# One LayerNorm subtraction moved behind the output projection's adds, and W2 loaded and multiplied in four quarters

## The chip, the cores and the metric

The kernel runs on all 8 cores of one Trainium2 chip, the same program on each, with 8,192 tokens of the batch per core and no traffic between cores. The metric is the device time in microseconds (us) of the slowest core. The engines are TensorE (PE in the profile; its weight loads are PEld), VectorE (DVE), ScalarE (ACT), GpSimd (POOL) and SyncE (SP); the last two only issue DMAs here.

## The reference, cut to what matters

```python
x = x + attn(layernorm(x))          # d = 1024
x = x + ffn(layernorm(x))

def attn(x):                        # chunks of 32 tokens
    Q = x @ W_q.T; K = x @ W_k.T; V = x @ W_v.T
    S = einsum('bncd,bnkd->bnck', Qc, Kc) * mask      # decay ** distance, causal
    O = einsum('bnck,bnkd->bncd', S, Vc)
    return (sigmoid(x @ W_g.T) * O) @ W_o.T + x

def ffn(x):
    h = gelu(x @ ternary(W1).T + b1)                  # 1024 -> 4096
    return h @ ternary(W2).T + b2                     # 4096 -> 1024
# ternary(w): scale = mean|w|; clip(round(w / scale), -1, 1)
```

## The kernel before

Tokens lie along the free dimension, features on the 128 partitions. The work goes in sub-tiles of 512 tokens, 16 of them (`i` from 0 to 15). Phase 1 runs the attention of all 16 sub-tiles and writes `xmid` to memory; a barrier follows; phase 2 runs the feed-forward part of all 16. Each engine executes its instructions strictly in the order in which the program was written (`P.op` appends to the list of its engine and derives semaphore waits from the names that an operation reads and writes). One semaphore counts each engine's operations, so a wait for a VectorE result is a wait for that place in VectorE's order.

**Phase 1, one sub-tile.** `xf += xns` on VectorE (L405); Q, K, gate and V projections on TensorE (L418 and L444, 64 matmuls of 512 columns each), copied out by ScalarE; `ln_a(i+2)`, the statistics of the sub-tile after the next (VectorE square L348, TensorE sums over features into the banks `psm` and `stsq` at L339, small rows on VectorE and ScalarE); the scores (L458), their mask multiply `sm` on VectorE (L463); the products with V (L477) with eight gate multiplies on VectorE (L482); then `ln_c(i+2)`, one large VectorE subtraction `sq = xbs - psm` over 4096 elements per partition (L367); then the output projection: for each of 8 output chunks `do`, 8 matmuls (L492) into the bank `psp[do % 2]` and one VectorE add into `xf` (L496); then `ln_d(i+2)`, the multiply by the reciprocal deviation (L372). `ln_c` and `ln_d` stand under `if i + 2 < nsub`, so sub-tiles 14 and 15 have neither. `ln_b` is empty.

Since there are two `psp` banks, the matmuls of chunk 2 wait until the add of chunk 0 has emptied its bank.

After that, GpSimd issues the store of `xmid` (L503), SyncE the load of `xf` for `i+2` (L329), and 18 steps of a list `psteps` follow. The list quantizes W1 and W2 in 64 tiles: a first pass sums absolute values (VectorE L266, L269; loads on GpSimd L260); `theta_chain` turns the sums into thresholds with two small matmuls (L281, L286) that wait for VectorE; a second pass makes ternary tiles (VectorE L303, L306; loads L296 and stores L309 on GpSimd, in one queue). The first pass fills the gaps after sub-tiles 0 to 6 and the first two steps of the gap after sub-tile 7; the thresholds follow there, and the second pass fills the rest of that gap and those after sub-tiles 8 to 14. A ternary store waits for the landing of the store before it, because both write `w1q` (or `w2q`). VectorE reaches L405 and L348 of the next sub-tile only behind these steps.

**Phase 2.** SyncE issues, in this order, `xb2` of sub-tile 0, W1 group 0, `xb2` of sub-tile 1, W1 group 1, and all of `w2s` (8 MB, L552). For every sub-tile, 4 groups of 64 matmuls against W1 (L617, 8 per accumulation), gelu on ScalarE (L621), then 8 chunks of 32 matmuls against `w2s` (L641), an add on VectorE (L645) and a store. A W1 group is loaded again for each sub-tile into one of two buffers, as soon as TensorE has left it.

Of the kernel before, what the change touches and what calls it, by code (L numbers as in the profile page):

```python
# [11 lines left out]
D = 1024  # L12
DC = 8
FF = 4096
FC = 32
# [89 lines left out]
def build_core_program(nsub=16, debug=False):  # L105
# [27 lines left out]
    w2q = nc.dram_tensor("w2q", [FF, D], BF16, kind=ikind)  # L133
# [3 lines left out]
    with stk:  # L137
        sems = {}
        for s in ("st", "sv", "ss", "sg",
                  "yc", "yx0", "yx1", "yb0", "yb1", "yg0", "yg1", "yw2", "yo", "ydbg",  # L140
                  "gw0", "gw1", "gw2", "gw3", "gw4", "gb0", "gb1",
                  "gs0", "gs1", "gs2", "gt0", "gt1", "gm0", "gm1", "gdbg"):
            sems[s] = stk.enter_context(nc.semaphore(s))
# [27 lines left out]
        P = Prog(nc, sems)  # L171
# [5 lines left out]
        def bc3(ps, nch):  # L177
            return bass.AP(ps, 0, [[SUB, 128], [0, nch], [1, SUB]])
# [7 lines left out]
        for _r in ("b1s", "b2s", "ldec", "cdiff", "cind"):  # L186
# [7 lines left out]
             reads=["ldec"], writes=["thr"])  # L194
        P.op("s", lambda e: e.activation(thr[0:1, 1:2], thr[0:1, 0:1], AF.Ln, bias=0.0, scale=1.0),
             reads=["thr"], writes=["thr"])
        P.op("t", lambda e: e.matmul(psm[:, 0:1], ones1f[:], thr[0:1, 1:2], start=True, stop=True),
             reads=["thr", "ones1f"], writes=["psm"])
        P.op("v", lambda e: e.tensor_copy(lncol[:], psm[:, 0:1]), reads=["psm"], writes=["lncol"])
        P.op("v", lambda e: e.tensor_scalar(mask[:], cdiff[:], lncol[:], None, ALU.mult),  # L200
             reads=["cdiff", "lncol"], writes=["mask"])
        P.op("s", lambda e: e.activation(cdiff[:], mask[:], AF.Exp, bias=0.0, scale=1.0),
             reads=["mask"], writes=["cdiff"])
        P.op("v", lambda e: e.tensor_tensor(mask[:], cdiff[:], cind[:], ALU.mult),
             reads=["cdiff", "cind"], writes=["mask"])


        with contextlib.ExitStack() as p1:
# [29 lines left out]
            for wi, (nm, dt_) in enumerate((("wq", wq_t), ("wk", wk_t), ("wg", wg_t),  # L238
                                            ("wv", wv_t), ("wo", wo_t))):
                ap = bass.AP(dt_, 0, [[D, 128], [128 * D, DC], [1, D]])  # L240
                P.op("g", lambda e, s=ws[nm], ap=ap: e.dma_start(s[:], ap),
                     writes=[nm], dma=True, dma_sem=f"gw{wi}")
# [100 lines left out]
            def bc3sb(t_):  # L343
                return bass.AP(t_, 0, [[SUB, 128], [0, DC], [1, SUB]])
# [17 lines left out]
            def ln_b(j):  # L362
                pass

            def ln_c(j):
                xbj, xbr = xbs[j % 2], f"xbs{j % 2}"
                P.op("v", lambda e, xbj=xbj: e.tensor_tensor(sq[:], xbj[:], bc3(psm, DC), ALU.subtract),  # L367
                     reads=[xbr, "psm"], writes=["sq"])

            def ln_d(j):  # L370
                xnj, xnr = xns[j % 2], f"xns{j % 2}"
                P.op("v", lambda e, xnj=xnj: e.tensor_tensor(xnj[:], sq[:], bc3sb(rows_c), ALU.mult),  # L372
                     reads=["sq", "rows_c"], writes=[xnr])
# [21 lines left out]
            for i in range(nsub):  # L395
# [7 lines left out]
                if debug and i == 0:  # L403
                    dump_fm("dxn", xn, xnr)
                P.op("v", lambda e, xfb=xfb, xn=xn: e.tensor_tensor(xfb[:], xfb[:], xn[:], ALU.add),  # L405
                     reads=[xnr, xfr], writes=[xfr])
# [30 lines left out]
                for grp in range(4):  # L437
                    for half in range(2):
                        pb = psp[half]
                        pbr = f"psp{half}"  # L440
                        def mmv(e, grp=grp, half=half, pb=pb, xn=xn):
# [9 lines left out]
                            reads=[pbr], writes=["vs"])  # L451
                if i + 2 < nsub:
                    ln_a(i + 2)
                def mms(e):
# [10 lines left out]
                    reads=["pss", "mask"], writes=["sm"])  # L465
# [6 lines left out]
                for dc in range(DC):  # L472
                    pb, pbr = obanks[dc % 4]
                    def mmo(e, dc=dc, pb=pb):
# [7 lines left out]
                    P.op("v", lambda e, dc=dc, pb=pb: e.tensor_tensor(  # L482
                        qs[:, dc, :], pb[:], gs_[:, dc, :], ALU.mult),
                        reads=[pbr, "gs"], writes=[f"qs{dc}"])
                if i + 2 < nsub:
                    ln_b(i + 2)
                    ln_c(i + 2)
                for do in range(DC):
                    pb = psp[do % 2]
                    pbr = f"psp{do % 2}"  # L490
                    for kc in range(DC):
# [3 lines left out]
                            reads=[f"qs{kc}", "wo"], writes=[pbr])  # L495
                    P.op("v", lambda e, do=do, pb=pb, xfb=xfb: e.tensor_tensor(  # L496
                        xfb[:, do, :], pb[:], xfb[:, do, :], ALU.add),
                        reads=[pbr, xfr], writes=[xfr])
                if i + 2 < nsub:
                    ln_d(i + 2)  # L500
                if debug and i == 0:
                    dump_fm("dgo", qs, "qs0")
                P.op("g", lambda e, i=i, xfb=xfb: e.dma_start(xmid_ap(i), xfb[:]),  # L503
                     reads=[xfr], writes=[f"xm{i}"], dma=True, dma_sem=f"gm{i % 2}")
# [8 lines left out]
            fence = []  # L513
# [9 lines left out]
        with contextlib.ExitStack() as p2:  # L523
            w2s = p2.enter_context(nc.sbuf_tensor("w2s", [128, FC, D], BF16))
# [4 lines left out]
            hs = p2.enter_context(nc.sbuf_tensor("hs", [128, FC, SUB], BF16))  # L529
# [4 lines left out]
            def load_w1g(gix):  # L534
                tb = gix % 2
                ap = bass.AP(w1q, (gix % 4) * D * 1024, [[1024, 128], [128 * 1024, DC], [1, 1024]])
                P.op("y", lambda e, tb=tb, ap=ap: e.dma_start(w1g[tb][:], ap),
                     reads=["w1q"], writes=[f"w1g{tb}"], dma=True, dma_sem=f"yg{tb}", extra_deps=fence)
# [10 lines left out]
            if nsub > 1:  # L549
                load_xb2(1)  # L550
            load_w1g(1)
            P.op("y", lambda e: e.dma_start(  # L552
                w2s[:], bass.AP(w2q, 0, [[D, 128], [128 * D, FC], [1, D]])),
                reads=["w2q"], writes=["w2s"], dma=True, dma_sem="yw2", extra_deps=fence)

            def ln2_square(xbuf, xres):
                P.op("v", lambda e, xbuf=xbuf: e.tensor_tensor(sq2[:], xbuf[:], xbuf[:], ALU.mult),
                     reads=[xres], writes=["sq2"])

            def ln2_stats(xbuf, xres):  # L560
                P.op("t", lambda e, xbuf=xbuf: mmst(e, xbuf, psm), reads=[xres, "oneM"], writes=["psm"])
                P.op("t", lambda e: mmst(e, sq2, stsq), reads=["sq2", "oneM"], writes=["stsq"])
# [5 lines left out]
            def ln2_rows_v():  # L568
                P.op("s", lambda e: e.activation(rows_b[:], psm[:], AF.Square, bias=0.0, scale=1.0),
                     reads=["psm"], writes=["rows_b"])  # L570
                P.op("v", lambda e: e.scalar_tensor_tensor(rows_c[:], stsq[:], 0.0, rows_b[:],  # L571
                                                           ALU.add, ALU.subtract),
                     reads=["stsq", "rows_b"], writes=["rows_c"])
# [24 lines left out]
            for i in range(nsub):  # L598
                buf = i % 2
                xb2b = xb2[buf]  # L600
                xb2r = f"xb2{buf}"
                nxt = i + 1 < nsub
                nbuf = (i + 1) % 2
                if nxt:
                    ln2_square(xb2[nbuf], f"xb2{nbuf}")
                for fg in range(4):
                    gix = i * 4 + fg
                    wb = w1g[gix % 2]
                    wbr = f"w1g{gix % 2}"
                    for fcol in range(8):  # L610
                        fc = fg * 8 + fcol
                        pb = psp[fcol % 2]
                        pbr = f"psp{fcol % 2}"
                        def mmw1(e, wb=wb, fcol=fcol, pb=pb):
                            last = None
                            for kc in range(DC):
                                last = e.matmul(pb[:], wb[:, kc, fcol * 128:(fcol + 1) * 128],  # L617
                                                xn2[:, kc, :], start=(kc == 0), stop=(kc == DC - 1))
                            return last
                        P.op("t", mmw1, reads=["xn2", wbr], writes=[pbr])  # L620
                        P.op("s", lambda e, fc=fc, pb=pb: e.activation(  # L621
                            hs[:, fc, :], pb[:], AF.Gelu, bias=b1s[:, fc:fc + 1], scale=1.0),
                            reads=[pbr, "b1s"], writes=["hs"])
                    if gix + 2 < nsub * 4:
                        load_w1g(gix + 2)
                    if nxt:
                        if fg == 0:
                            ln2_stats(xb2[nbuf], f"xb2{nbuf}")
                            ln2_rows_v()
                        elif fg == 2:  # L630
                            ln2_m_sub(xb2[nbuf], f"xb2{nbuf}")
                        elif fg == 3:
                            ln2_rstd_s()
                            ln2_r_mul()
                for do in range(DC):
                    pb = pso[do % 2]
                    pbr = f"pso{do % 2}"
                    def mmw2(e, do=do, pb=pb):
                        last = None
                        for fc in range(FC):  # L640
                            last = e.matmul(pb[:], w2s[:, fc, do * 128:(do + 1) * 128],  # L641
                                            hs[:, fc, :], start=(fc == 0), stop=(fc == FC - 1))
                        return last
                    P.op("t", mmw2, reads=["hs", "w2s"], writes=[pbr])
                    P.op("v", lambda e, do=do, pb=pb, xb2b=xb2b: e.scalar_tensor_tensor(  # L645
                        outst[:, do, :], pb[:], b2s[:, do:do + 1], xb2b[:, do, :], ALU.add, ALU.add),
                        reads=[pbr, "b2s", xb2r], writes=["outst"])
                if i + 2 < nsub:
                    load_xb2(i + 2)
                P.op("y", lambda e, i=i: e.dma_start(out_ap(i), outst[:]),  # L650
                     reads=["outst"], writes=[f"out{i}"], dma=True, dma_sem="yo")

            for s in ("yo", "yb0", "yb1", "yg0", "yg1", "yw2"):
                P.raw_wait("y", s, P.cnt[s])
            replay("p2")
    return nc
# [44 lines left out]
```

How the kernel before makes its waits and increments, by code:

```python
    def _wait(self, eng, ev):  # L40
        sem_name, val = ev
        if val <= 0:
            return
        assert val <= self.cnt[sem_name], (sem_name, val, self.cnt[sem_name])
        lw = self.last_wait[eng]
        if lw.get(sem_name, 0) >= val:
            return
        lw[sem_name] = val
        h = self.sems[sem_name]
        self.items[self.phase][eng].append(lambda e, h=h, v=val: e.wait_ge(h, v))
# [30 lines left out]
        def item(e, fn=fn, h=h, amt=amt):  # L81
            last = fn(e)
            last.then_inc(h, amt)
```

## Time and profile before

| | us |
|---|---|
| time, median of 2 runs (3318.87 and 3324.8) | 3321.84 |
| time of the profiled execution | 3316.74 |
| its span on the slowest core (core 3) | 3315.2 |
| spans of the 8 cores | 3296.8 to 3315.2 |
| TensorE busy | 3100.1 (94%) |
| VectorE busy | 865.6 (26%) |
| ScalarE busy | 794.1 (24%) |
| GpSimd busy | 138.4 (4%) |

The profile is of core 3. Phase 1 takes its first 1416 us or so, phase 2 starts its loads at 1429 us. The busy time of TensorE says how full it is, not how fast its clock is: the profile lists the granted clock apart from it, as a share of full speed.

### The profile page before, as it was taken

How to read it: one execution, taken by the hardware profiler on the slowest of the kernel's cores; microseconds unless marked ns; L12 is line 12 of the kernel's file. 1: busy time of each engine (PE TensorE's matmuls, PEld its weight loads, DVE VectorE, ACT ScalarE, POOL GpSimd, SP SyncE). 2: the span in 40 equal slices, each digit the busy share in tenths (PEclk: the TensorE clock that was granted, in tenths of full speed). 3: DMA queues.
4: the chain of work that ended last, by engine and by line, in shares of the span. 5: the costliest groups of instructions: out<-in, count | busy, mean ns of one | idle time of the engine just before them, and what ended most of it. 6: DMA issues, size and time to landing. Idle time of an engine off the chain costs nothing.

```text
span 3315.2 us, 36369 instructions; the slowest of 8 cores (3296.8 to 3315.2 us)
## 1 busy us (share of the span) xinstructions
PE 3100.1 (94%) x14854; PEld 1412.6 (43%) x14854; DVE 865.6 (26%) x812; ACT 794.1 (24%) x1186; POOL 138.4 (4%) x233
## 2 busy tenths in 40 slices
PE   3999999989999999959999999999999999999998
PEld 1444444444444444424444444444444444444443
DVE  2244444444554454220111111111111111111100
ACT  1222222222222222211321231132123113212310
POOL 0000000001111111000000000000000000000000
PEclk7999999999999999979999999999999999999999
DMA  9544444445555544171422342243224224322420
GB/s 171 77 111 108 108 103 110 104 106 121 137 137 137 137 124 124 36 224 68 140 95 85 101 136 68 76 140 102 83 95 140 68 74 138 111 79 91 140 76 26
DMA packets 183364, 356.92 MB, mean 108 GB/s; under 512 B 5794, under 2 KB 55202, under 8 KB 183202
## 3 DMA queue, kind: packets, MB, share of 16 engines
q1 hardware_dynamic: 121170, 226.65, 22.2%
q0 software_dynamic: 62032, 127.94, 17.5%
q8 instruction: 122, 2.00, 0.2%
q14 instruction: 40, 0.33, 0.0%
HBM read 314.72 MB, written 67.11 MB: 115 GB/s over the span
## 4 chain that ended last, share of the span: by engine, by line
PE 54%; ACT 1%; DMA 1%; DVE 0%; issue 0%; ACTq 0%; SPq 0%; DVEq 0%
PE pso L641 27%; PE psp L617 26%; PE psm L339 1%; PE stsq L339 1%; ACT hs L621 1%; DMA w1g<-w1q 1%; ACT L621 1%; DMA xb<-xmid 0%; DVE sq L586 0%; DVE xn L590 0%; DVE outst L645 0%; DVE rows_c L571 0%; ACTq L50 0%; SPq L50 0%; DVEq L50 0%
## 5 line engine op out<-in xcount | busy, mean ns | idle before, releaser
L617 PE MATMUL psp<-xn,w1g 128*128 128x512 bf16 x4096 | 894.0, 380 | 18.0 <-DVE xn L590 7.8
L641 PE MATMUL pso<-hs,w2s 128*128 128x512 bf16 x4096 | 886.6, 379 | 15.4 <-ACT hs L621 15.4
L617 PEld LDWEIGHTS psp<-xn,w1g 128*128 128x128 bf16 x4096 | 400.0, 98 | 507.1 <-issue 29.3
L641 PEld LDWEIGHTS pso<-hs,w2s 128*128 128x128 bf16 x4096 | 399.6, 98 | 502.4 <-issue 22.8
L621 ACT ACTIVATE hs<-psp,b1s 128x512 bf16<-128x512 f32 x512 | 350.2, 687 | 537.9 <-PE psp L617 537.8
L645 DVE SCALAR_TENSOR_TENSOR outst<-pso,b2s,xb 128x512 f32<-128x512 f32 x128 | 96.1, 751 | 782.9 <-PE pso L641 782.9
L492 PE MATMUL psp<-qs,wos 128*128 128x512 bf16 x1024 | 244.4, 394 | 44.9 <-DVE xf L496 39.6
L418 PE MATMUL psp<-xns,wqs 128*128 128x512 bf16 x1024 | 228.1, 384 | 21.5 <-DMA wqs<-wq_t 21.5
L418 PE MATMUL psp<-xns,wgs 128*128 128x512 bf16 x1024 | 226.0, 379 | 5.9 <-ACT gs_ L424 5.9
L444 PE MATMUL psp<-wvs,xns 128*128 128x512 bf16 x1024 | 223.6, 379 | 0.0
L418 PE MATMUL psp<-xns,wks 128*128 128x512 bf16 x1024 | 223.6, 379 | 0.0
L621 ACT ACT_TABLE_LOAD x16 | 20.5, 1283 | 828.3 <-PE psp L617 828.3
L428 ACT CAST qs<-psp 128x512 bf16<-128x512 f32 x128 | 75.0, 586 | 503.4 <-PE psp L418 498.8
L590 DVE TENSOR_TENSOR xn<-sq,rows_c 128x4096 bf16<-128x4096 bf16 x16 | 36.7, 2292 | 605.2 <-ACT rows_c L578 605.1
L492 PEld LDWEIGHTS psp<-qs,wos 128*128 128x128 bf16 x1024 | 100.5, 101 | 181.8 <-issue 83.1
L418 PEld LDWEIGHTS psp<-xns,wqs 128*128 128x128 bf16 x1024 | 101.2, 99 | 145.7 <-issue 28.0
L418 PEld LDWEIGHTS psp<-xns,wgs 128*128 128x128 bf16 x1024 | 99.1, 98 | 130.1 <-issue 12.8
L418 PEld LDWEIGHTS psp<-xns,wks 128*128 128x128 bf16 x1024 | 100.3, 98 | 120.7
L444 PEld LDWEIGHTS psp<-wvs,xns 128*128 128x128 bf16 x1024 | 100.1, 98 | 120.9
L496 DVE TENSOR_TENSOR xf<-psp,xf 128x512 f32<-128x512 f32 x128 | 88.4, 691 | 123.0 <-PE psp L492 121.5
L266 DVE TENSOR_REDUCE pcol<-stg 128x1 f32<-128x1024 f32 x64 | 78.0, 1219 | 155.3 <-DMA stg<-w_t 151.9
L449 ACT CAST vs<-psp 128x512 bf16<-128x512 f32 x128 | 75.0, 586 | 145.8 <-PE psp L444 145.8
(76 smaller groups left out, 1316.0 us busy)
## 6 DMA issues: line engine op xcount, KB each, us to landing
w1g<-w1q SPq DMA_DIRECT2D x64, 2048.0 KB, 9.6
stg<-w_t POOLq DMA_DIRECT2D x128, 512.0 KB, 7.7
xf<-x_t SPq DMA_DIRECT2D x16, 2048.0 KB, 20.0
out_t<-outst SPq DMA_DIRECT2D x16, 2048.0 KB, 12.5
xbs<-x_t POOLq DMA_DIRECT2D x16, 1024.0 KB, 12.5
xmid<-xf POOLq DMA_DIRECT2D x16, 1024.0 KB, 8.6
xb<-xmid SPq DMA_DIRECT2D x16, 1024.0 KB, 7.3
w1q<-wt POOLq DMA_DIRECT2D x32, 256.0 KB, 2.6
```

The source lines that it names most:

```text
L266: P.op("v", lambda e, tb=tb: e.tensor_reduce(pcol[:], stg[tb][:], AX.X, ALU.add, apply_absolute_value=True), reads=[f"stg{tb}"], writes=[" ...
L339: last = e.matmul(dst[:], oneM[:], src_[:, kc, :], start=(kc == 0), stop=(kc == DC - 1))
L418: last = e.matmul(pb[:], wsb[:, kc, do * 128:(do + 1) * 128], xn[:, kc, :], start=(kc == 0), stop=(kc == DC - 1))
L428: P.op("s", lambda e, do=do, pb=pb, dst=dst: e.copy(dst[:, do, :], pb[:]), reads=[pbr], writes=wr)
L444: last = e.matmul(pb[:], xn[:, kc, grp * 128:(grp + 1) * 128], ws["wv"][:, kc, half * 512:(half + 1) * 512], start=(kc == 0), stop=(kc == ...
L449: P.op("s", lambda e, grp=grp, half=half, pb=pb: e.copy(vs[:, grp, half * 512:(half + 1) * 512], pb[:]), reads=[pbr], writes=["vs"])
L492: P.op("t", lambda e, do=do, kc=kc, pb=pb: e.matmul(pb[:], ws["wo"][:, kc, do * 128:(do + 1) * 128], qs[:, kc, :], start=(kc == 0), stop=( ...
L496: P.op("v", lambda e, do=do, pb=pb, xfb=xfb: e.tensor_tensor(xfb[:, do, :], pb[:], xfb[:, do, :], ALU.add), reads=[pbr, xfr], writes=[xfr])
L617: last = e.matmul(pb[:], wb[:, kc, fcol * 128:(fcol + 1) * 128], xn2[:, kc, :], start=(kc == 0), stop=(kc == DC - 1))
L621: P.op("s", lambda e, fc=fc, pb=pb: e.activation(hs[:, fc, :], pb[:], AF.Gelu, bias=b1s[:, fc:fc + 1], scale=1.0), reads=[pbr, "b1s"], wri ...
L641: last = e.matmul(pb[:], w2s[:, fc, do * 128:(do + 1) * 128], hs[:, fc, :], start=(fc == 0), stop=(fc == FC - 1))
L645: P.op("v", lambda e, do=do, pb=pb, xb2b=xb2b: e.scalar_tensor_tensor(outst[:, do, :], pb[:], b2s[:, do:do + 1], xb2b[:, do, :], ALU.add, ...
```

## The change

In phase 1 the call of `ln_c(i + 2)` moves from ahead of the output projection to behind its eight adds, directly ahead of `ln_d(i + 2)`; the call of the empty `ln_b` goes. The instructions and their number stay the same. In phase 2 the one load of `w2s` becomes four loads of 2 MB, each with a name and a semaphore of its own, and each accumulation of 32 matmuls is issued as four operations of 8, each of which increments TensorE's semaphore and reads only its own quarter.

```diff
-                if i + 2 < nsub:
-                    ln_b(i + 2)
-                    ln_c(i + 2)
                 for do in range(DC):
                     ...
                     P.op("v", lambda e, do=do, pb=pb, xfb=xfb: e.tensor_tensor(
                         xfb[:, do, :], pb[:], xfb[:, do, :], ALU.add), ...
                 if i + 2 < nsub:
+                    ln_c(i + 2)
                     ln_d(i + 2)
...
-            P.op("y", lambda e: e.dma_start(
-                w2s[:], bass.AP(w2q, 0, [[D, 128], [128 * D, FC], [1, D]])),
-                reads=["w2q"], writes=["w2s"], dma=True, dma_sem="yw2", extra_deps=fence)
+            for qrt in range(4):
+                ap = bass.AP(w2q, qrt * 8 * 128 * D, [[D, 128], [128 * D, 8], [1, D]])
+                P.op("y", lambda e, qrt=qrt, ap=ap: e.dma_start(w2s[:, qrt * 8:(qrt + 1) * 8, :], ap),
+                     reads=["w2q"], writes=[f"w2s{qrt}"], dma=True,
+                     dma_sem="yw2" + "abcd"[qrt], extra_deps=fence)
...
-                    def mmw2(e, do=do, pb=pb):
-                        last = None
-                        for fc in range(FC):
-                            last = e.matmul(pb[:], w2s[:, fc, do * 128:(do + 1) * 128],
-                                            hs[:, fc, :], start=(fc == 0), stop=(fc == FC - 1))
-                        return last
-                    P.op("t", mmw2, reads=["hs", "w2s"], writes=[pbr])
+                    for qrt in range(4):
+                        def mmw2(e, do=do, pb=pb, qrt=qrt):
+                            last = None
+                            for fc in range(qrt * 8, (qrt + 1) * 8):
+                                last = e.matmul(pb[:], w2s[:, fc, do * 128:(do + 1) * 128],
+                                                hs[:, fc, :], start=(fc == 0), stop=(fc == FC - 1))
+                            return last
+                        P.op("t", mmw2, reads=["hs", f"w2s{qrt}"], writes=[pbr])
```

## Rows read from the trace of the kernel before

**Rows 1.** Page, part 1: engine, busy us (share of the span), instructions.
```profile
PE 3100.1 (94%) x14854; PEld 1412.6 (43%) x14854; DVE 865.6 (26%) x812; ACT 794.1 (24%) x1186; POOL 138.4 (4%) x233
```

**Rows 2.** Waits of TensorE, core 3: us in total, times, longest us.
```profile
PE psp L492 <- DVE xf L496: 39.6, 14, 2.8
...
PE psm L281 <- DVE pacc L269: 6.2, 1, 6.2
...
PE stsq L339 <- DVE sq L348: 5.3, 3, 2.9
...
PE psp L617 <- DMA w1g<-w1q: 3.0, 1, 3.0
```

**Rows 3.** Timeline of VectorE, sub-tiles 6 and 7: start us, us, instruction, [idle before].
```profile
634.42 0.69 DVE L463 TENSOR_TENSOR sm<-pss,mask 128x512 bf16<-128x512 f32 x1 [1.09 <-PE pss L458]
...
658.08 0.69 DVE L496 TENSOR_TENSOR xf<-psp,xf 128x512 f32<-128x512 f32 x1 [1.03 <-PE psp L492]
...
719.05 0.69 DVE L463 TENSOR_TENSOR sm<-pss,mask 128x512 bf16<-128x512 f32 x1 [1.10 <-PE pss L458]
...
725.18 4.41 DVE L367 TENSOR_TENSOR sq<-xbs,psm 128x4096 bf16<-128x4096 bf16 x1
...
741.03 0.69 DVE L496 TENSOR_TENSOR xf<-psp,xf 128x512 f32<-128x512 f32 x1 [1.04 <-PE psp L492]
```

**Rows 4.** Timeline of VectorE, sub-tile 14, which has no ln_c.
```profile
1319.39 0.69 DVE L463 TENSOR_TENSOR sm<-pss,mask 128x512 bf16<-128x512 f32 x1 [2.84 <-PE pss L458]
...
1338.38 0.69 DVE L496 TENSOR_TENSOR xf<-psp,xf 128x512 f32<-128x512 f32 x1 [1.03 <-PE psp L492]
```

**Rows 5.** Windows over output projections: engines busy us (instructions), PEclk, DMA share, GB/s.
```profile
219.00:237.00 18.00, 14.84 (x60) 6.06 (x59) 10.65 (x12) 0.00 (x0) 0.00 (x0) 0.91 0.00 1
...
1242.00:1260.00 18.00, 14.67 (x61) 6.08 (x62) 10.80 (x12) 0.00 (x0) 0.00 (x0) 0.91 0.00 0
1323.00:1341.00 18.00, 17.45 (x85) 7.81 (x83) 9.95 (x15) 0.59 (x1) 1.39 (x2) 1.00 0.00 1
```

**Rows 6.** Timeline of TensorE at the thresholds, and the window behind them (columns of Rows 5).
```profile
747.05 0.19 PE L281 MATMUL psm<-pacc,onecol 128*1 128x2 f32 x2 [6.19 <-DVE pacc L269]
...
748.00:760.00 12.00, 12.00 (x47) 5.12 (x48) 4.31 (x6) 2.93 (x5) 1.39 (x3) 0.83 0.90 204
```

**Rows 7.** Timelines of VectorE and TensorE, sub-tile 7, first pass over the weights.
```profile
699.83 2.28 DVE L348 TENSOR_TENSOR sq<-xbs 128x4096 bf16<-128x4096 bf16 x1
...
715.27 1.89 PE L339 MATMUL stsq<-sq,oneM 128*128 128x512 bf16 x8
```

**Rows 8.** Timelines from sub-tile 10 to 11, second pass: GpSimd, SyncE, VectorE, TensorE.
```profile
1009.44 0.54 POOL L296 DMA_DIRECT2D stg<-w_t  x1
...
1031.47 0.55 POOL L309 DMA_DIRECT2D w1q<-wt  x1 [11.45 <-DMA w1q<-wt]
...
1014.42 0.37 SPq L329 DMA_DIRECT2D xf<-x_t  x1
...
1016.26 0.75 DVE L303 TENSOR_SCALAR wt<-stg,nthr_col 128x1024 bf16<-128x1024 f32 x1 [7.95 <-DMA stg<-w_t]
...
1032.76 0.75 DVE L303 TENSOR_SCALAR wt<-stg,nthr_col 128x1024 bf16<-128x1024 f32 x1 [12.30 <-DMA stg<-w_t]
...
1061.16 2.29 DVE L348 TENSOR_TENSOR sq<-xbs 128x4096 bf16<-128x4096 bf16 x1
...
1063.59 3.16 PE L339 MATMUL stsq<-sq,oneM 128*128 128x512 bf16 x8 [2.87 <-DVE sq L348]
```

**Rows 9.** Page, part 6: DMA issues, count, KB each, median us from issue to landing.
```profile
w1g<-w1q SPq DMA_DIRECT2D x64, 2048.0 KB, 9.6
...
w2s<-w2q SPq DMA_DIRECT2D x1, 8192.0 KB, 41.6
```

**Rows 10.** Chain that ended last, a sub-tile of phase 2: start us, us, what.
```profile
1592.78 41.45 PE psp L617 x192
...
1635.15 55.41 PE pso L641 x256
```

More of the change, by code:

```diff
@@ L139, in build_core_program @@
         for s in ("st", "sv", "ss", "sg",
-                  "yc", "yx0", "yx1", "yb0", "yb1", "yg0", "yg1", "yw2", "yo", "ydbg",
+                  "yc", "yx0", "yx1", "yb0", "yb1", "yg0", "yg1",
+                  "yw2a", "yw2b", "yw2c", "yw2d", "yo", "ydbg",
                   "gw0", "gw1", "gw2", "gw3", "gw4", "gb0", "gb1",
@@ L651, in build_core_program @@
                      reads=["outst"], writes=[f"out{i}"], dma=True, dma_sem="yo")
-            for s in ("yo", "yb0", "yb1", "yg0", "yg1", "yw2"):
+            for s in ("yo", "yb0", "yb1", "yg0", "yg1", "yw2a", "yw2b", "yw2c", "yw2d"):
                 P.raw_wait("y", s, P.cnt[s])
```

## The prediction

> **What bounds the kernel now.** I read the engine totals first. TensorE is busy for 94% of the span, and the next engine for 26% [rows 1]. So TensorE sets the time nearly everywhere, and only two things can move the time: its idle time and its clock. I therefore went to the waits of TensorE next. The largest repeated one is L492 waiting for the add L496: 39.6 us in 14 waits of up to 2.8 us [rows 2]. Fourteen is the number of sub-tiles that have an `ln_c`. The timeline of VectorE shows how the wait arises: the 4.41 us subtraction L367 starts at 725.18 in sub-tile 7, right behind the last gate multiply and ahead of the first add [rows 3]. TensorE fills both `psp` banks in the meantime and then stands. Last I looked at the clock in windows over the output projections. In eight of the fourteen sub-tiles with an `ln_c` the window has a granted clock of 0.91 of full speed (the first and the last of the eight are shown, the other six read the same), in the six others and in both sub-tiles without `ln_c` it is 1.00 [rows 5].
>
> **The move of `ln_c`, gain.** The kernel itself holds the case without it: sub-tile 14 has no `ln_c`. From the start of the mask multiply to the start of the last add it takes 1338.38 - 1319.39 = 18.99 us there [rows 4]. Sub-tile 7 takes 741.03 - 719.05 = 21.98 us and sub-tile 6 takes 658.08 - 634.42 = 23.66 us, with the same work on TensorE [rows 3]. The first difference, 2.99 us, is the wait with its edges. The further 1.68 us of sub-tile 6 is the clock: 18 us at 0.91 are worth 1.62 us less work than at 1.00 [rows 5]. So the stall costs 14 x 2.99 = 41.9 us, and what the clock loses behind it costs 8 x 1.68 = 13.4 us. After the change the first add can start once chunk 0 is done, while TensorE works on chunk 1 for 1.7 us (8 matmuls at 55.41 / 256 = 0.216 us [rows 10]). The add takes 0.69 us [rows 3], so the bank is free in time. I take the whole 2.99 us, and the whole 1.68 us too, since no window without the stall shows a lowered clock. Together: 55.3 us.
>
> **Where the stall goes.** The subtraction isn't gone. It now stands behind the last add, with `ln_d` and all the weight steps behind it. So relative to TensorE, VectorE is 4.4 us later in each gap. Four places could feel that.
>
> - First pass (gaps after sub-tiles 0 to 6). The first reader is the sum of squares in `ln_a`. In sub-tile 7 the square ends at 702.11 and TensorE takes it up at 715.27 [rows 7], 13 us of cover. 4.4 us fit in; cost 0.
> - Thresholds. L281 stands in TensorE's queue ahead of the next projection and waits for VectorE's sums: 6.19 us idle [rows 6]. All of VectorE ahead of it is dense, so the 4.4 us go straight onto this wait, once: cost 4.4 us. The clock is already 0.83 over the 12 us behind that wait [rows 6], about 2 us of work lost (12 x 0.17); the longer wait may prolong it, 0 to 2 us more. I take 0, because most of that loss is paid already.
> - Second pass. Here there's no cover. From sub-tile 10 to 11 the square ends at 1063.45 and TensorE waited 2.87 us for it [rows 8]; three of the six statistics that follow a second-pass gap waited, 5.3 us in all [rows 2]. What decides is whether the 4.4 us travel down the chain. Behind the first ternary tile, VectorE stands idle for 7.95 us for a load that GpSimd issues before that tile's store, and behind the third for 12.30 us more [rows 8]. The first idle stretch takes up 4.4 us. What moves is the store of the first tile and the load queued behind it on GpSimd, from 1009.44 to about 1013.8, still ahead of SyncE's load of `xf` at 1014.42 [rows 8]. The third tile can then be late, but its store waits for another DMA until 1031.47 in any case [rows 8], some 11 us behind the tile. So I take 0. From the other side, if all of it came through, it would be 4.4 us in each of six sub-tiles, 26 us.
> - `xbs`, `psm` and `sq` are next written in the following sub-tile, behind all of this, and the store of `xmid` and the load of `xf` don't wait for `ln_c`. Cost 0.
>
> **W2 in four quarters.** Before, TensorE never waited for `w2s` in the list of waits; the one DMA wait at that place is 3.0 us for a W1 group [rows 2]. So a finer wait on W2 gains nothing. `w2s` lands 41.6 us after issue; four loads of 2 MB at the 9.6 us of a W1 group, one behind the other, would be 38.4 us [rows 9]. The bytes and the order on the queue are the same, so the W1 group queued behind lands about when it did: 0, with 3 us either way, the size of the wait itself. The 384 additional semaphore steps of TensorE (16 x 8 chunks x 3) I price by two runs in phase 2: groups of 8 take 41.45 / 192 = 0.2159 us for each matmul, groups of 32 take 55.41 / 256 = 0.2164 us [rows 10]. The shorter groups are not dearer. Cost 0.
>
> The Trainium skill, page "DMA: Bandwidth & Descriptors", section "Anatomy of one DMA — SWDGE (gpsimd) path", fits a fixed 2.0 us for every DMA beside its bytes. If that applied to each quarter on this queue, the W1 load behind them would be 6 us later and the sum would lose 6 us. No row here shows a load cut up.
>
> **Sum.** 41.9 + 13.4 - 4.4 = 50.9 us. The profiled execution took 3316.7 us, so it would take 3265.8 us. The median of the runs shown stands 5.1 us above that execution; taken off the median, the sum gives 3270.9 us. I forecast 3270 us.
>
> **The rivals.**
>
> - *The clock still falls.* The stall goes, but the short waits around the mask and gate multiplies stay, and they could be enough to lower the clock in eight of fourteen sub-tiles. Against it: both sub-tiles without `ln_c` have the same short waits and 1.00 [rows 5]. For it: two windows are few, when six with the stall also read 1.00. Then 41.9 - 4.4 = 37.5 us, giving 3284 us. The Trainium skill has a rule in this direction, in "TensorE: Matmul & The Clock Gate", section "A second HAM failure mode: psum-queue depth-cycling": frequent short idle times between groups of matmuls can make the clock go back and forth, with no long stall needed. By that rule the dips would stay.
> - *The wait moves to the statistics.* Shifting the first store and the second load into the time of the `xf` load delays the whole second-pass chain. For it: there's no cover [rows 2, 8]. Against it: the two idle stretches. With all 4.4 us in six sub-tiles and a lowered clock behind each such wait (3.16 us for the eight matmuls where 1.89 us is usual [rows 7, 8], so 1.3 us) this costs up to 34 us and leaves 17 us: 3305 us. With half of the delay it costs 21 us: 3291 us.
> - *Slower.* The four-way split of the accumulations costs TensorE something at each of the 384 added group ends. From 50.9 / 384 = 0.13 us each the gain is gone. At 0.3 us each, 115 us, the result is 3386 us. The equal pace of short and long groups [rows 10] speaks against any such price.
> - *No effect.* Something else holds chunk 2 (the bank of chunk 0 for another reason), and the time stays at 3322 us. Sub-tile 14 speaks against it [rows 4].
>
> **How the numbers follow.** Forecast as summed, own range 3259 to 3277 us: 0.68. Its lower end is reached if the 5.3 us of waits at the statistics and the 3 us at the W1 group happen to close as well, its upper end with 2 us at the thresholds and 3 us at the W1 group. Clock still falls: 0.12. Wait moves to the statistics: 0.14, about half of it below 3291 us. No effect: 0.03. Slower: 0.03. The range from 3259 to 3291 us holds the first two and half of the third, some 0.86. Within 2%, about what a measurement of this kernel can tell from no change, means 3255 to 3388 us: all of the cases but the far ends, 0.95. Faster by over 2% needs another 15 us that I find nowhere: 0.04. Slower by over 2%: 0.01.
>
> **What would show it.** The wait of L492 for L496 (39.6 us) should be gone from TensorE's list; the windows over the output projections should read 1.00 throughout; mask multiply to last add should be 19.0 us in all sixteen sub-tiles; the wait of L281 should be 10.6 us. If the dips stay, those windows still read 0.91. If the wait moves, the row of `stsq` waiting for L348 grows from 5.3 us towards 20 us or more. In phase 2 a chunk should still take 6.9 us (55.41 / 8) and the wait for the W1 group should stay near 3 us. I'm wrong above all if the second-pass chain is bound by the load or the store that the change makes later, which the timeline doesn't settle.

## The result and the profile after

The changed kernel takes 0.985 of the time before (95% interval 0.982 to 0.988). The profiled execution took 3261.05 us, against 3316.74 us before, 55.7 us less; its span is 3259.5 us on the slowest core, core 7. The median over all eleven runs is 3367.24 us (before, over ten runs, 3381.58 us), because in about half of the executions of either kernel the cores of one die have a lower granted clock (0.82 to 0.96 instead of 0.98 or 0.99 in the changed kernel), and the ratio leaves those out. The five timed runs that remain have a median of 3268.1 us, against 3318.9 us for the five of the kernel before: 50.7 us less.

The engine totals and the costliest groups of the page after (columns as in [rows 1]; for a group: busy us, mean ns of one, idle time before):

```profile
span 3259.5 us, 36404 instructions; the slowest of 8 cores (3246.9 to 3259.5 us)
PE 3083.3 (95%) x14854; PEld 1411.1 (43%) x14854; DVE 868.7 (27%) x812; ACT 794.0 (24%) x1186; POOL 138.7 (4%) x233
...
L643 PE MATMUL pso<-hs,w2s 128*128 128x512 bf16 x4096 | 886.6, 379 | 15.4 <-ACT hs L622 15.4
...
L490 PE MATMUL psp<-qs,wos 128*128 128x512 bf16 x1024 | 228.7, 379 | 5.4 <-DVE qs L483 3.5
```

L490 is the output projection (L492 before), L643 the multiplication with W2 (L641 before). TensorE is bound as before. The output projection has no idle time for the adds any more, and the mean of its matmuls is 379 ns, that of L643, where the kernel before had 394 ns. The waits of TensorE, core 7, in the columns of [rows 2]:

```profile
PE psm L282 <- DVE pacc L270: 10.7, 1, 10.7
...
PE stsq L340 <- DVE sq L349: 4.4, 2, 4.1
...
PE psp L618 <- DMA w1g<-w1q: 2.2, 1, 2.2
```

The first row of [rows 2], 39.6 us for L496, has no successor. In exchange the threshold matmul waits 10.7 us instead of 6.2 us. The timeline of VectorE in sub-tile 6 of the changed kernel, from the mask multiply (L464) to `ln_c` (L368), answers to [rows 3]:

```profile
610.27 0.69 DVE L464 TENSOR_TENSOR sm<-pss,mask 128x512 bf16<-128x512 f32 x1 [1.09 <-PE pss L459]
...
617.17 0.69 DVE L494 TENSOR_TENSOR xf<-psp,xf 128x512 f32<-128x512 f32 x1 [0.70 <-PE psp L490]
...
629.26 0.69 DVE L494 TENSOR_TENSOR xf<-psp,xf 128x512 f32<-128x512 f32 x1 [1.03 <-PE psp L490]
629.87 4.41 DVE L368 TENSOR_TENSOR sq<-xbs,psm 128x4096 bf16<-128x4096 bf16 x1
```

Now VectorE waits for TensorE ahead of the first add, and not the other way round. From mask multiply to last add it takes 629.26 - 610.27 = 18.99 us, exactly the figure of sub-tile 14 in [rows 4]. It is the same within 0.02 us in all sixteen sub-tiles on all eight cores. A window over an output projection (columns of [rows 5]) reads 1.00 in the clock column where eight of fourteen read 0.91; the second row is the window over the wait for the thresholds:

```profile
214.00:232.00 18.00, 17.45 (x86) 7.83 (x84) 10.06 (x14) 0.59 (x1) 1.33 (x2) 1.00 0.00 1
...
710.00:731.00 21.00, 10.83 (x38) 4.65 (x39) 9.68 (x9) 1.82 (x4) 1.99 (x3) 0.67 0.77 165
```

**Where the time came from, on one core.** The two pages are of different cores, so I compare core 3 with core 3 (3315.2 and 3257.2 us, 58.0 us less). From the mask multiply of sub-tile 0 to that of sub-tile 15 it takes 1395.35 - 131.68 = 1263.7 us before and 1337.37 - 128.57 = 1208.8 us after: 54.9 us less. The other 3.1 us lie in the start: the mask multiply of sub-tile 0 already comes 3.1 us earlier. The 54.9 us split up as follows:

| part | forecast | measured on core 3 |
|---|---|---|
| stall and lowered clock, sub-tiles 0 to 13 | -55.3 | -55.2 |
| threshold matmul and the clock behind it | +4.4 | +5.2 |
| waits at the statistics in the second pass | 0 | -5.2 |
| from sub-tile 14 to 15 (cause open) | 0 | +0.35 |

The waits at the statistics differ between executions and cores. The same split on each of the eight cores gives, as a mean, -55.7, +4.6, -0.6 and +0.35 us, together -51.3 us, where the forecast had -50.9; the -5.2 us and a part of the +5.2 us belong to core 3 alone. By core, the third part lies between -5.2 and +4.7 us.

### The profile page after: what moved, and what is told of

It reads as the page before. It is cut to its first block, busy times and chain, and to the rows that moved or that the text cites. A ratio compares the mean times of both kernels' runs of the same rounds, so it can differ in the third digit from the quotient of the medians.

```text
span 3259.5 us, 36404 instructions; the slowest of 8 cores (3246.9 to 3259.5 us)
## 1 busy us (share of the span) xinstructions
PE 3083.3 (95%) x14854; PEld 1411.1 (43%) x14854; DVE 868.7 (27%) x812; ACT 794.0 (24%) x1186; POOL 138.7 (4%) x233
## 4 chain that ended last, share of the span: by engine, by line
PE 55%; ACT 1%; DMA 1%; issue 0%; DVE 0%; ACTq 0%; SPq 0%; DVEq 0%
PE pso L643 27%; PE psp L618 26%; PE psm L340 1%; PE stsq L340 1%; ACT hs L622 1%; ACT L622 1%; DMA w1g<-w1q 1%; DMA xb<-xmid 0%; DVE sq L587 0%; DVE xn L591 0%; ACT L570 0%; DVE outst L647 0%; DVE rows_c L572 0%; ACT rows_b L570 0%; ACTq L50 0%
## 5 line engine op out<-in xcount | busy, mean ns | idle before, releaser
L643 PE MATMUL pso<-hs,w2s 128*128 128x512 bf16 x4096 | 886.6, 379 | 15.4 <-ACT hs L622 15.4
L643 PEld LDWEIGHTS pso<-hs,w2s 128*128 128x128 bf16 x4096 | 399.6, 98 | 502.4 <-issue 22.8
L490 PE MATMUL psp<-qs,wos 128*128 128x512 bf16 x1024 | 228.7, 379 | 5.4 <-DVE qs L483 3.5
L490 PEld LDWEIGHTS psp<-qs,wos 128*128 128x128 bf16 x1024 | 98.3, 98 | 128.8 <-issue 19.2
L429 ACT CAST ks<-psp 128x512 bf16<-128x512 f32 x128 | 75.0, 586 | 145.5 <-PE psp L419 145.5
## 6 DMA issues: line engine op xcount, KB each, us to landing
out_t<-outst SPq DMA_DIRECT2D x16, 2048.0 KB, 14.2
```

Of the source, the lines that this page charges most:

```text
L429: P.op("s", lambda e, do=do, pb=pb, dst=dst: e.copy(dst[:, do, :], pb[:]), reads=[pbr], writes=wr)
L490: P.op("t", lambda e, do=do, kc=kc, pb=pb: e.matmul(pb[:], ws["wo"][:, kc, do * 128:(do + 1) * 128], qs[:, kc, :], start=(kc == 0), stop=( ...
```

## The experiments

My theory is the one of the forecast: all of the gain is the stall of the output projection and the clock behind it, W2 in quarters does nothing, and the subtraction moved behind costs something only at the thresholds. The rivals are that the W2 quarters carry part of it, that the clock falls for another reason, and that the delay travels through the second pass.

**One part alone, `e1_move_only`.** The kernel before with only this edit:

```diff
-                    ln_b(i + 2)
-                    ln_c(i + 2)          # ahead of the output projection
...
+                    ln_c(i + 2)          # behind its adds
                     ln_d(i + 2)
```

> The kernel before with ln_c moved behind the adds and nothing of the W2 change. Theory (the whole effect is the stall of L492 and the clock behind it): all of the gain is here, 51 us less than before (ratio about 0.985), mask multiply to last add 19.0 us in every sub-tile, the threshold matmul waits 10.7 us, the W2 load is issued in one piece of about 5 us. Rival (the W2 quarters carry a part of the gain): a ratio clearly above 0.985.

Measured: ratio 0.984 (0.9826 to 0.9855), profiled execution 3268.8 us. Mask multiply to last add is 19.0 us everywhere and the threshold matmul waits 10.7 us. The ratio is that of the whole change within the intervals, so the move is the whole effect as far as these runs resolve it.

**The other part alone, `e2_w2_only`.** The kernel before with the four loads and the four-way split of the accumulations, `ln_c` at its old place:

```diff
-            P.op("y", ... w2s[:] <- w2q, writes=["w2s"], dma_sem="yw2")
+            for qrt in range(4):
+                P.op("y", ... w2s[:, qrt * 8:(qrt + 1) * 8, :] <- w2q, writes=[f"w2s{qrt}"])
...
+                    for qrt in range(4):     # 8 matmuls each, one operation each
```

> The kernel before with W2 in four quarters and nothing of the move. Theory: the same time as before within 3 us (ratio 1.000), the list of TensorE's waits keeps its 39.6 us for L496, SyncE is held for some 27 us by the four issues where one took 4.8 us, and the wait for the third W1 group stays at 2 to 4 us. Rival: SyncE comes free too late for the third W1 group, which adds up to 6 us; or the 384 added semaphore steps cost something, which would show as more than 55.41 us for the 256 matmuls of a sub-tile.

Measured: ratio 0.9992 (0.9972 to 1.0012). TensorE's waits, and SyncE's timeline at the start of phase 2 (start us, us held):

```profile
PE psp L492 <- DVE xf L496: 39.6, 14, 2.8
...
PE psp L619 <- DMA w1g<-w1q: 2.1, 1, 2.1
```

```profile
1441.53 25.96 SPq L554 DMA_DIRECT2D w2s<-w2q  x4
1468.58 49.13 SPq L537 DMA_DIRECT2D w1g<-w1q  x4
```

The stall is there in full. The 256 matmuls of a sub-tile take 55.41 us as in [rows 10]; the 384 added group ends cost nothing. But one thing did change: the four issues hold SyncE for 26 us, where the one issue held it for 4.8 us. SyncE came free at 1467.5 us, and the next W1 group could be issued at 1468.6 us, when TensorE left its buffer. In the changed kernel the two lie even closer:

```profile
1388.22 26.86 SPq L553 DMA_DIRECT2D w2s<-w2q  x4
1415.45 47.56 SPq L536 DMA_DIRECT2D w1g<-w1q  x4
```

The last quarter is through at 1388.22 + 26.86 = 1415.08 us and the issue comes at 1415.45 us. So this edit was free by less than half a microsecond there, and on core 1 of the same execution it wasn't quite: SyncE came free at 1411.31 us, 0.3 us after TensorE had left the buffer. The wait for that W1 group, taken over all eight cores, is 2.6, 3.1 and 2.9 us in the three kernels with quarters and 3.5 to 5.6 us in the seven without; the quarters seem to help it by 1 or 2 us. That is within what the wait differs by from core to core (0.3 to 6.2 us in `e2_w2_only`), and the time doesn't show it.

**Another cure for the stall, `e3_four_banks`.** `ln_c` stays ahead, and the projection gets more banks:

```diff
+                wbanks = [(psp[0], "psp0"), (psp[1], "psp1"), (pso[0], "pso0"), (pso[1], "pso1")]
                 for do in range(DC):
-                    pb = psp[do % 2]
-                    pbr = f"psp{do % 2}"
+                    pb, pbr = wbanks[do % 4]
```

> The kernel before, ln_c at its old place, but the output projection cycles over four banks (psp0, psp1, pso0, pso1) instead of two. Theory (TensorE stood only because both psp banks were full): the stall and the lowered clock go as with the move, 55 us, and the threshold matmul still waits 6.2 us, not 10.7, so it is 4 to 6 us faster than the move: ratio about 0.983. Rival (VectorE's order matters beyond the banks): the gates or adds are late somewhere else and some of the 39.6 us stays.

Measured: ratio 0.9857 (0.981 to 0.9904), profiled execution 3260.4 us. VectorE in sub-tile 7, and the threshold matmul:

```profile
698.02 4.41 DVE L367 TENSOR_TENSOR sq<-xbs,psm 128x4096 bf16<-128x4096 bf16 x1
702.35 1.48 DVE L496 TENSOR_TENSOR xf<-psp,xf 128x512 f32<-128x512 f32 x2
703.94 1.49 DVE L496 TENSOR_TENSOR xf<-pso,xf 128x512 f32<-128x512 f32 x2
```

```profile
716.91 0.19 PE L281 MATMUL psm<-pacc,onecol 128*1 128x2 f32 x2 [6.19 <-DVE pacc L269]
```

The adds are 4.4 us late as before, four of them in a row, and TensorE doesn't stand: a sub-tile takes 79.96 us from mask multiply to mask multiply, the same as with the move. So it was the two banks that made VectorE's order matter. The sub-tile with the thresholds is 88.9 to 89.6 us long by core, against 93.3 to 94.9 us in the changed kernel, so this cure is about 5 us better there. The ratio's interval is too wide to show 5 us; by the time alone it isn't settled.

**More delay behind the adds, `e4_twice_behind`.** The changed kernel with a second subtraction of the same size:

```diff
                     P.op("v", ... xnj = xbj - psm ...)      # ln_extra, result overwritten by ln_d
+                    ln_extra(i + 2)
                     ln_c(i + 2)
                     ln_d(i + 2)
```

> The changed kernel with one more subtraction of the size of ln_c ahead of ln_c, behind the adds (its result is overwritten). VectorE is 4.4 us later in every gap once more. Theory (the second pass over the weights is bound by its DMAs, with about 3 to 8 us of idle VectorE ahead of its second tile): the threshold wait grows by 4.3 us to 15 us, the waits for the statistics stay under some 10 us, together 5 to 12 us more than the changed kernel. Rival (the delay travels down the chain): 4.4 us in each of six sub-tiles, 26 us more, with a lowered clock behind each.

Measured, in a single execution: a span of 3273.7 us on the slowest core, 14.2 us more than the changed kernel; the median core has 10 us more, where I expected 5 to 12 us. TensorE's waits on core 7, and VectorE behind `ln_d` in a gap of the second pass:

```profile
PE psm L282 <- DVE pacc L270: 15.1, 1, 15.1
...
PE stsq L340 <- DVE sq L349: 9.6, 4, 3.5
```

```profile
987.50 0.75 DVE L304 TENSOR_SCALAR wt<-stg,nthr_col 128x1024 bf16<-128x1024 f32 x1
...
989.55 0.75 DVE L304 TENSOR_SCALAR wt<-stg,nthr_col 128x1024 bf16<-128x1024 f32 x1
...
999.33 0.83 DVE L304 TENSOR_SCALAR wt<-stg,nthr_col 128x1024 bf16<-128x1024 f32 x1 [7.63 <-DMA stg<-w_t]
```

The threshold wait grew by another 4.3 us, as forecast. In the gap, the idle time ahead of the second tile is used up (0 here, 7.95 us in [rows 8]) but 7.6 us stand ahead of the third. The waits at the statistics, as a mean over the eight cores, are 6.2 us, against 1.2 us in the changed kernel and 1.6 us before (2.0 us in `e1_move_only` and 2.8 us in `e2_w2_only`, also one with the delay and one without). So 4.4 us of delay cost nothing that these waits can show, and 8.7 us begin to come through, but only 5 us in six sub-tiles and not 26. This also says what the row "-5.2" in the table is: core 3 had 5.3 us of such waits before and 1.7 us after, while the mean over the cores hardly moved (1.6 and 1.2 us). It's luck of that core, not an effect of the change.

**A longer stall, `e5_twice_ahead`.** The kernel before with the same additional subtraction ahead of `ln_c`, both ahead of the projection:

```diff
-                    ln_b(i + 2)
+                    ln_extra(i + 2)
                     ln_c(i + 2)
```

> The kernel before with one more subtraction of the size of ln_c ahead of ln_c, both ahead of the output projection (its result is overwritten). Theory: the wait of L492 for the adds grows by 4.3 us in each of 14 sub-tiles, from 2.8 to 7.2 us, and the clock is lowered behind it in more than eight of them, since the longer idle time is what lowers it: 60 to 75 us more than before. Rival (the clock falls for another reason, the short matmuls and waits ahead of the projection): still seven to nine of fourteen, 60 us more.

Measured, in a single execution: 3392.6 us, 75.9 us more than the profiled execution of the kernel before and 68.9 us more than the median of its seven comparable runs of the same round (3323.7 us). The wait, and three of the fourteen windows over the projections (core 0):

```profile
PE psp L498 <- DVE xf L502: 100.2, 14, 7.2
```

```profile
135.00:153.00 18.00, 10.24 (x40) 3.90 (x39) 13.27 (x10) 0.00 (x0) 0.00 (x0) 0.81 0.00 0
...
1045.00:1063.00 18.00, 10.24 (x38) 3.74 (x37) 13.31 (x10) 0.00 (x0) 0.00 (x0) 0.72 0.00 0
...
1314.00:1332.00 18.00, 10.29 (x41) 4.12 (x43) 13.74 (x11) 0.00 (x0) 0.00 (x0) 0.81 0.00 0
```

A standstill of 7.2 us lowers the clock every time: thirteen windows read 0.81 and one 0.72. Of the 75.9 us, 14 x 4.33 = 60.6 us are the longer waits. On core 0 the fourteen stretches from mask multiply to last add are 25.5 us longer than standstill and work explain, against 13.5 us in the eight stretches of the kernel before: 12 us more for the clock. The range that I gave, 60 to 75 us, holds one of the two differences and is just missed by the other, and the clock fell in all fourteen.

**A shorter stall, `e6_half_ahead`.** The kernel before with the subtraction cut in two halves of 2048 elements:

```diff
-                    ln_b(i + 2)
-                    ln_c(i + 2)
+                    ln_c_half(i + 2, 0)      # chunks 0 to 3, ahead of the projection
...
+                    ln_c_half(i + 2, 1)      # chunks 4 to 7, behind the adds
                     ln_d(i + 2)
```

> The kernel before with ln_c cut in two: half of it (2.2 us) ahead of the output projection, half behind the adds. The stall of L492 shrinks from 2.8 to some 0.6 us. Theory (it is the long stall that lowers the clock): no sub-tile with a lowered clock, 14 x 0.6 = 9 us slower than the move alone, ratio about 0.987. Rival (any standstill there is enough): half of the sub-tiles still show 0.91 over the projection, 13 us more, ratio about 0.991.

Measured: ratio 0.9866 (0.9842 to 0.989). The wait and the first window (core 7):

```profile
PE psp L497 <- DVE xf L501: 9.7, 14, 0.7
```

```profile
137.00:155.00 18.00, 16.65 (x81) 7.41 (x82) 11.31 (x15) 0.00 (x0) 0.17 (x1) 1.00 0.00 0
```

Fourteen standstills of 0.7 us, and all fourteen windows read 1.00. Mask multiply to last add is 0.85 us longer than without any stall in all 112 cases (14 sub-tiles, 8 cores), with no second value. So the lowered clock needs the long standstill: at 0.7 us never, at 2.8 us in 66 of 112 cases of the kernel before (7 to 9 of fourteen by core), at 7.2 us always.

**A better version, first step, `e7_banks_thresholds`.** Four banks, and the last two weight sums are taken between the adds of sub-tile 7:

```diff
                         reads=[pbr, xfr], writes=[xfr])
+                    if i == 7 and do in (4, 6):
+                        pq.pop(0)()          # the last two sums
+                if i == 7:
+                    pq.pop(0)()              # theta_chain, ahead of ln_d
                 if i + 2 < nsub:
                     ln_d(i + 2)
```

> The kernel of the four banks, and in sub-tile 7 the two last weight sums are taken between the adds and the thresholds right behind the last add, ahead of ln_d. Theory: the wait of the threshold matmul goes from 6.2 us to under 1.5 us and the clock behind it isn't lowered (about 2 us more): 62 us less than before, ratio about 0.981, some 11 us less than the changed kernel. Rival (the second pass over the weights then comes too late for sub-tile 8, whose statistics had 10 to 17 us of cover): the wait turns up at the statistics of sub-tile 8 and the gain is that of the four banks, 0.983.

Measured: ratio 0.9798 (0.9774 to 0.9822). The waits on core 6, the slowest:

```profile
PE stsq L339 <- DVE sq L348: 8.0, 3, 3.2
...
PE psm L281 <- DVE pacc L269: 0.7, 1, 0.7
```

The wait for the thresholds is gone, and that sub-tile takes 81.8 us instead of 89 us with the four banks alone. So the rival came true in part, and some of the gain is given back one to three sub-tiles later: the waits at the statistics are 4.3 us as a mean over the cores, where the four banks alone had 1.3 us. The chain of the second pass has no cover, so what starts earlier on TensorE only meets it sooner.

**Second step, `e8_banks_thresholds_spread`.** The same with the quantization steps spread by what each gap can carry, which brings the thresholds into sub-tile 6:

```diff
-                    if i == 7 and do in (4, 6):
+                    if i == 6 and do in (4, 6):
...
-                if i == 7:
+                if i == 6:
...
-                for _ in range(per_sub - 3 * (i == 7)):
+                for _ in range(21 if i < 6 else (14 if i == 6 else 15)):
```

> The kernel of four banks and early thresholds, with the 18 steps for each gap spread otherwise: 21 in each of the first six gaps, so that the thresholds fall in sub-tile 6, and 15 in each of the later ones. Theory (the second pass over the weights has 9 tiles for each gap and no cover, at 4.1 to 4.4 us a tile, while the first pass has 10 to 18 us of cover): the second pass with 7.5 tiles for each gap gains some 6 us of cover, the first pass keeps 4 to 10 us, and the waits for the statistics (0.5 to 8.0 us by core in the kernel without the spreading) go to nearly nothing: 2 to 6 us less than that kernel, ratio about 0.979. Rival (the first pass with 10.5 tiles for each gap runs out of cover): new waits at the statistics in sub-tiles 1 to 6, time as without the spreading or more.

Measured: ratio 0.9795 (0.9781 to 0.9809), median 3251.4 us. TensorE at the thresholds, now in sub-tile 6:

```profile
629.86 0.19 PE L281 MATMUL psm<-pacc,onecol 128*1 128x2 f32 x2 [0.68 <-DVE pacc L269]
630.55 0.35 PE L286 MATMUL psm<-thr,ones1f 1*128 1x2 f32 x2 [0.50 <-DVE thr L283]
```

No core waits at the statistics any more, and from sub-tile 1 on the square is ready 4 us or more ahead in the first pass and 1.8 us or more in the second. All sub-tiles take 79.96 us except the one with the thresholds (81.79 us) and the last two. The interval lies wholly below that of the changed kernel, so this version beats both. Whether the spreading adds something to the first step isn't settled by the ratios, 0.9795 and 0.9798; that its waits are gone is.

## Why the prediction was right or wrong

**The time: wrong as stated, and the step that failed is the last one.** I forecast 3270 us in a range of 3259 to 3291 us; the median of all runs is 3367 us. The sum said 50.9 us less and the comparable runs gave 50.7 us less (3318.9 to 3268.1 us), with a ratio of 0.985 where 3270 / 3321.8 is 0.984. What failed is "taken off the median, the sum gives 3270.9 us": I took two runs that agreed to 6 us as the spread of all runs, and the range has no term for that spread at all. The ten runs of the kernel before lie between 3316 and 3928 us with a median of 3381.6 us, 60 us above the 3321.8 us that I started from, and the eleven of the changed kernel between 3262 and 3851 us. No experiment here asks what spreads them. A forecast of the saving was safe here; a forecast of the median wasn't. That the saving agrees to 0.2 us is luck: the interval of the ratio leaves 41 to 59 us, and the profiled executions differ by 55.7 us. The two ends of my own range don't follow from the terms that I named either: 5.3 and 3 us below 3270.9 us is 3262.6 us and not 3259, and 5 us above it is 3275.9 us and not 3277.

**Stall and clock, 55.3 us: right.** 55.2 us on core 3 and 55.7 us as a mean over the cores. Sub-tile 14 of the kernel before was the changed kernel in small, and its 18.99 us came out to the hundredth.

**The rival "the clock still falls": refuted.** No window over a projection reads below 1.00 in the changed kernel (but the very last, 0.97, in which TensorE's work ends), though all the short waits around the mask and gate multiplies are still there, and `e6_half_ahead` adds one of 0.7 us without harm. The rule of the Trainium skill, page "TensorE: Matmul & The Clock Gate", section "A second HAM failure mode: psum-queue depth-cycling", has frequent short idle times send the clock back and forth. In the changed kernel's trace the idle times of some 0.2 to 0.9 us around the mask and gate multiplies leave the windows over the projections at 1.00; what these runs show is a dependence on the length of one standstill.

**Thresholds, 4.4 us: right.** The wait went from 6.19 us to 10.7 us on every core. With the clock behind it the part is 5.2 us on core 3, and 3.2 to 5.2 us by core with a mean of 4.6 us. My bound for the clock was 0 to 2 us and I took 0; the mean leaves 0.1 us for it, core 3 leaves 0.7 us.

**Second pass, 0: right, but one step of the reason was wrong.** In the changed kernel VectorE still stands for 2.94 us ahead of the second tile of a gap (core 7):

```profile
977.70 0.75 DVE L304 TENSOR_SCALAR wt<-stg,nthr_col 128x1024 bf16<-128x1024 f32 x1
...
982.78 0.75 DVE L304 TENSOR_SCALAR wt<-stg,nthr_col 128x1024 bf16<-128x1024 f32 x1 [2.94 <-DMA stg<-w_t]
```

The idle stretch takes up the delay, as forecast. But I also wrote that the second load would still be issued ahead of SyncE's load of `xf`. In the gaps after sub-tiles 8 to 13 on the eight cores it was so in all 48 before and in only one of 48 after. The third tile is late for it: as a mean over the gaps after sub-tiles 8 to 12, VectorE stands idle for 8.8 us ahead of it, where it was 0.3 us, and for 2.2 us instead of 10.1 us ahead of the fourth. That costs nothing at the end of the gap: the square of the next statistics ends 56.1 us behind the start of the last add before as well as in the changed kernel, and 57.9 us in `e4_twice_behind`. The rival with 21 to 34 us lost is refuted by the changed kernel, and `e4_twice_behind` shows that its threshold lies between 4.4 and 8.7 us of delay.

**W2 in quarters, 0: right in time, but I overlooked a resource.** I wrote that "the bytes and the order on the queue are the same", and left out how long the issues themselves hold SyncE. The fixed cost of each DMA that the Trainium skill fits for DMAs issued by GpSimd ("DMA: Bandwidth & Descriptors", section "Anatomy of one DMA — SWDGE (gpsimd) path"), by which I estimated that the sum would lose 6 us, doesn't add up on SyncE's queue: the last quarter is issued at 1407.0 us and lands 22.5 us later, 41.3 us after the first issue, against 41.6 us in one piece, and the wait behind it didn't grow. That these 22 us more of SyncE cost nothing was a margin of 0.4 us on core 7, and of none on core 1, that I hadn't looked at.

**The rivals "slower" and "no effect"** are refuted by the 55.41 us for 256 matmuls in groups of 8, and by the missing wait.

## What to carry to other kernels

When two buffers separate a producer from a consumer, look for the longest instruction that the consumer's engine executes ahead of emptying the first; here one of 4.4 us behind 1.7 us chunks cost 3 us a round, and either its place or two more banks cured it. If the first or last iterations of a loop lack the suspected instruction, they are a free experiment that prices the change to the hundredth. After moving work behind, list every instruction that waits for the same engine in the gap, also those that occur once: it was the single threshold matmul, not the sixteen repeated places, that took the 5 us back.

## What the runs showed of the hardware that I had not expected

The clock of TensorE depended here on the length of a single standstill in a graded way: 0.7 us never lowered it, 2.8 us did in 66 of 112 cases and mostly in turn with the cases where it didn't, and 7.2 us always did. The waits at the statistics, at another place of the sub-tile, say the same in the ten traces: none of 76 waits of up to 1.9 us was followed by a lowered clock, 10 of 20 between 2.0 and 3.25 us were, and so were all 13 longer ones. What decides between the two outcomes at 2.8 us no run here shows. With 7.2 us part of the time at the lower clock passes while the engine stands anyway: the windows read 0.81 instead of 0.91, yet the loss beyond the standstill is mostly no larger. From mask multiply to the end of the last add it most often takes 28.47 us, where it takes 19.68 us without a stall, and 2.99 + 4.33 = 7.32 us of the difference are the standstill with its edges. That leaves 1.5 us a sub-tile, against 1.7 us at 2.8 us (the largest is 2.9 us).

Cutting one load of 8 MB into four of 2 MB held the issuing engine for 26 to 27 us instead of 4.8 us on the slowest cores (24 us in `e4_twice_behind`), while the last byte came at about the same time. The issues of the quarters took 3.7 to 8.9 us each in the changed kernel. The same trace has two W1 groups of 2 MB ahead of them: the first was issued in 0.37 us, the second, with loads in flight, in 7.26 us. I take it that each is held until the queue has room; no run here tests that reason.
